# Row sums over 32 block numbers a load and one-hots by per-tile scalars in a four-layer graph network

**Profile.** How to read it: one execution, slowest core, us unless ns; L and a number is a source line. 1 busy time by engine, 2 the same in 40 slices (tenths; PEclk the granted TensorE clock), 3 DMA queues, 4 the chain that set the end, 5 groups by cost and what they waited for, 6 DMA issues and landing times.

```text
span 15095.4 us, 185623 instructions
## 1 busy us (share of the span) xinstructions
PE 5825.8 (39%) x43035; PEld 4810.4 (32%) x43140; DVE 6332.0 (42%) x22208; ACT 2070.9 (14%) x8809; POOL 10253.4 (68%) x10600
## 2 busy tenths in 40 slices
PE   7101003555644111112521111157888884444442
PEld 3000002333333000002421111136787884444442
DVE  9101104667754000002611111125777775665666
ACT  0000000000002111110000000014566662000000
POOL 4777777777773777775077777725777773777774
PEclk9555555768755555555555555558999996555555
DMA  4444448111123111112311111134555555333334
GB/s 109 127 126 139 126 140 68 52 50 52 52 52 59 46 46 46 46 46 60 85 22 19 19 19 19 19 41 109 127 130 129 130 130 98 80 80 80 80 80 81
DMA packets 1400727, 1138.35 MB, mean 75 GB/s; under 512 B 445658, under 2 KB 1261153, under 8 KB 1400001
## 3 DMA queue, kind: packets, MB, share of 16 engines
q0 software_dynamic: 335264, 554.74, 16.9%
q1 hardware_dynamic: 1049351, 567.53, 16.1%
q10 hardware_dynamic: 15778, 12.82, 0.3%
HBM read 871.70 MB, written 262.57 MB: 75 GB/s over the span
## 4 chain that ended last, share of the span: by engine, by line
POOL 55%; issue 19%; PE 5%; DVE 3%; DMA 2%; ACT 1%; DVEq 0%; SPq 0%; ACTq 0%; POOLq 0%
POOL work L792 44%; POOL rows_b L807 11%; DVE work L1836 1%; PE ps L1231 1%; PE ps L1275 0%; PE ps L1274 0%; PE ps L1349 0%; DMA work<-edges_a 0%; DVE work L1804 0%; PE ps L1273 0%; PE ps L1351 0%; PE ps L1350 0%; DMA work<-q_tab,pay_a 0%; DVE work L1750 0%; PE ps L1200 0%
## 5 line engine op out<-in xcount | busy, mean ns | idle before, releaser
L792 POOL DMA_INDIRECT work<-q_tab,pay_a x1760 | 1696.8, 964 | 917.2 <-issue 532.5
L792 POOL DMA_INDIRECT work<-h_tab,pay_a x1760 | 1670.9, 949 | 738.1 <-issue 536.1
L792 POOL DMA_INDIRECT work<-z_tab,work x1760 | 1769.2, 1005 | 539.2 <-issue 535.4
L792 POOL DMA_INDIRECT work<-in_x_dram,pay_a x1760 | 1717.4, 976 | 545.5 <-issue 535.7
L807 POOL DMA_INDIRECT rows_b<-work,big x1760 | 1687.1, 959 | 540.1 <-issue 536.4
L760 POOL DMA_INDIRECT edges_a<-work x1660 | 1624.6, 979 | 566.4 <-issue 508.3
L1572 DVE TENSOR_TENSOR big<-big,ps 128x128 f32 (+1 forms) x5280 | 1497.5, 284 | 967.6 <-PE ps L1098 564.5
L1817 DVE TENSOR_SCALAR work<-work,iota_p 128x512 bf16<-128x512 bf16 (+1 forms) x1320 | 559.2, 424 | 2423.9 <-PE ps L1211 1991.4
L1575 DVE TENSOR_TENSOR work<-iota,work 128x512 bf16<-128x512 f32 (+1 forms) x880 | 606.4, 689 | 2034.7 <-PE ps L1245 2034.7
L1098 PE MATMUL ps<-work 128*128 128x128 f32 x3520 | 760.0, 383 | 1682.2 <-DMA work<-in_x_dram,pay_a 1355.3
L1387 PE MATMUL ps<-work 128*128 128x129 f32 x3520 | 916.8, 441 | 1243.0 <-DVE work L1564 1239.0
(11 more groups left out here) (332 smaller groups left out, 12147.9 us busy)
## 6 DMA issues: line engine op xcount, KB each, us to landing
work<-lo_rows SPq DMA_DIRECT2D x1320, 128.0 KB
work<-edges_a SPq DMA_DIRECT2D x440, 256.0 KB
work<-in_edge_attr_dram SPq DMA_DIRECT2D x166, 640.0 KB
rows_b<-work SPq DMA_DIRECT2D x80, 550.0 KB
work<-rows_b SPq DMA_DIRECT2D x110, 400.0 KB, 3.2
work<-in_x_dram,pay_a POOLq DMA_INDIRECT x1760
rows_b<-work,big POOLq DMA_INDIRECT x1760
work<-z_tab,work POOLq DMA_INDIRECT x1760
```

Of the source, the lines that this page charges most:

```text
L792: pool.indirect_dma_start(out=ring[:, at:at + width], out_offset=None, in_=table, in_offset=bass.IndirectOffsetOnAxis(ap=pay[:, e, 1:2], a ...
```

**Old kernel.**

| | us |
|---|---|
| median of 3 runs | 15107.23 (15099.97 to 15110.89) |
| profiled execution, its own time | 15097.36 |
| its span, first to last instruction | 15095.4 |
| POOL busy | 10253.4 (68%) |
| DVE busy | 6332.0 (42%) |
| PE busy | 5825.8 (39%) |
| ACT busy | 2070.9 (14%) |

**Computes.**

```
L0: feat_neigh = segment_sum(weight * x[dst], src);  branch(x) + branch(feat_neigh)   # linear, relu, norm
L1: twice: agg = segment_sum(x[src], dst); h = relu((x + agg) @ W1 + b1); bn; h @ W2 + b2; bn; leaky
L2: msg = relu(norm([x[src], x[dst], attr] @ W + b)); out = segment_sum(msg, src)
L3: h = x @ K; score from h[src], h[dst]; out = segment_sum(h[dst] * alpha, src)
```

**Change tried.**

- Placement of sort A: five parts of at most 512 columns instead of four of up to 591, so that a step takes one PSUM bank; eight buffers of compares (eq_p) and eight banks instead of four pairs; the copies follow the compares by DEEP = 6 steps, not two.
- The self branch's roots on ACT come every fifth group from 82 on, not every third from 84 on; the table is stored at group 154, not 132.
- Pass 1: DVE adds a group's sums three groups later, not two; sort B's histogram compares have four buffers, not two; its placement copies come one lap later.
- Message scatter: eight turned one-hots and eight PSUM banks, instead of two and four.
- Row sums (chunk_sums): PE loads 32 block numbers for two chunks at once, waits once a chunk for all its one-hots, and the ring of one-hots has eight groups instead of four.
- Second gathers: POOL's ring has five chunks (80 tiles) instead of eight groups (32 tiles) and is waited for once a chunk; DVE copies a chunk's 16 positions to lo_chunk and makes the one-hots with one bf16 tensor_scalar a tile, in a ring of eight groups; PE loads 16 block numbers and waits for the chunk's gathers once. The later passes' semaphore counts are adapted (last_got).

The diff's core:

```diff
-        PARTS = ((0, 160), (160, 480), (480, 1070), (1070, COLS))
+        PARTS = ((0, 160), (160, 500), (500, 1010), (1010, 1520), (1520, COLS))
+        DEEP = 6
...
-            gathers(p2, z_tab, H3, pay_b_i, p2.mm, 2 * GROUPS, rows_h)
+            for c in range(TILES // CHUNK):
+                if c >= 5:
+                    pool.wait_ge(p2.mm, 2 * GROUPS + (c - 4) * (CHUNK // G))
+                for j in range(CHUNK):
+                    at, e = (c % 5 * CHUNK + j) * H3, c * CHUNK + j
+                    pool.indirect_dma_start(out=rows_h[:, at:at + H3], out_offset=None, in_=z_tab,
+                                            in_offset=bass.IndirectOffsetOnAxis(ap=pay_b_i[:, e, 1:2], axis=0)).then_inc(got[c % 5], 16)
...
-                if s % 3 == 0 and 84 <= s < 84 + 3 * NSTEPS:
-                    act.wait_ge(own.var, (s - 84) // 3 + 1)
+                if s % 5 == 2 and 82 <= s < 82 + 5 * NSTEPS:
+                    act.wait_ge(own.var, (s - 82) // 5 + 1)
...
-                if s == 132:
+                if s == 154:
...
-            def chunk_sum(s, k, u):
+            def chunk_sums(s, k, u):
+                bl = load_blocks(ONLY_PE, blk_b, s, 2 * CHUNK)
+                for h in range(2):
+                    c = 2 * s + h
+                    pe.wait_ge(s1.oh, c * 4 + (GROUPS + 4))
+                    pe.sem_inc(begun, 1)
+                    for n in range(CHUNK // G):
+                        for j in range(G):
+                            for f in range(3):
+                                m = pe.matmul(ps_flat[:, bass.ds(bl[h * CHUNK + n * G + j] * H, H)], lhsT=onehot_h[:, 4 * h + n, j],
+                                              rhs=chunk[:, (2 * k + h) % 5, n * G + j, f * H:(f + 1) * H], start=False, stop=True, skip_group_check=True)
+                        m.then_inc(s1.mm, 1)
...
+            def gather_sum(s, k, u):
                 bl = load_blocks(ONLY_PE, blk_b, s, CHUNK)
+                pe.wait_ge(got[k % 5], u * (32 * CHUNK) + (2 * per_pass + (k // 5 + 1) * (16 * CHUNK)))
...
-                wait(dve, s1.mm, s + (GROUPS - 3))
+                wait(dve, s1.mm, s + (GROUPS - 7))
...
             def gathered_onehot(s, k, u):
-                wait(dve, p2.mm, s + (2 * GROUPS - 3))
-                plain_onehot(p2, k, pay_b[:, bass.ds(s * G, G), 0:1], onehot_h)
+                c = k // 4
+                if k % 4 == 0:
+                    dve.tensor_copy(lo_chunk[:, c % 5, :], pay_b[:, bass.ds(u * (10 * CHUNK) + c * CHUNK, CHUNK), 0]).then_inc(p2.pst, 1)
+                    dve.wait_ge(p2.pst, u * 10 + (GROUPS + c + 1))
+                wait(dve, p2.mm, s + (2 * GROUPS - 7))
+                for j in range(G):
+                    ins = dve.tensor_scalar(onehot_h[:, k % 8, j], iota_h[:, :], lo_chunk[:, c % 5, k % 4 * G + j:k % 4 * G + j + 1], None, ALU.is_equal)
+                ins.then_inc(p2.oh, 1)
```

More of the change, by code:

```diff
@@ L498, in gnn_program @@
         HIST, SCAN, PLACE = 56, 152, 176
-        PARTS = ((0, 160), (160, 480), (480, 1070), (1070, COLS))
+        PARTS = ((0, 160), (160, 500), (500, 1010), (1010, 1520), (1520, COLS))
+        DEEP = 6
         PLACED = len(PARTS) * NB
         FILLED = 16 * ((TILES - COLS) // FILL_A)
-        assert all(a % SG == 0 and b - a <= 2 * BANK for a, b in PARTS)
+        assert all(a % SG == 0 and b - a <= BANK for a, b in PARTS)
         def blocks_of(table, s):
@@ L890, in message_out @@
                 wait(act, got[k], u * (16 * G) + z1.got0)
-                act.activation(message[:, k, :, 0:H3], ps[:, k % 4, 0:G * H3].rearrange("p (j f) -> p j f", f=H3), ACT.Copy).then_inc(z1.staged, 1)
+                act.activation(message[:, k, :, 0:H3], ps[:, k, 0:G * H3].rearrange("p (j f) -> p j f", f=H3), ACT.Copy).then_inc(z1.staged, 1)
                 act.activation(message[:, k, :, H3:H3 + 3], pb_a[:, bass.ds(s * G, G), :], ACT.Copy).then_inc(z1.staged, 1)
@@ L1041, in _ @@
                     pe.wait_ge(o.eqp, q + 1)
-                    wait(pe, o.took, q - 3)
-                    for c, at in enumerate(range(a, b, BANK)):
-                        to, cols = ps[:, 2 * (q % 4) + c, 0:min(BANK, b - at)], slice(at, min(at + BANK, b))
-                        pe.matmul(to, lhsT=before_h[:, :], rhs=eq[:, q % 4, cols], start=True, stop=False)
-                        pe.matmul(to, lhsT=row_of[:, s, :], rhs=base_lo[:, cols], start=False, stop=False)
-                        m = pe.matmul(to, lhsT=row_of[:, s, :], rhs=base_hi[:, cols], start=False, stop=True)
-                    m.then_inc(o.pos, 1)
+                    wait(pe, o.took, q - 7)
+                    to = ps[:, q % 8, 0:b - a]
+                    pe.matmul(to, lhsT=before_h[:, :], rhs=eq_p[:, q % 8, 0:b - a], start=True, stop=False)
+                    pe.matmul(to, lhsT=row_of[:, s, :], rhs=base_lo[:, a:b], start=False, stop=False)
+                    pe.matmul(to, lhsT=row_of[:, s, :], rhs=base_hi[:, a:b], start=False, stop=True).then_inc(o.pos, 1)
             pe.wait_ge(o.ranked, len(PARTS) + 2)
@@ L1207, in z_of @@
                 pe.wait_ge(z1.oht, s + 1)
-                wait(pe, z1.staged, 2 * s - 6)
+                wait(pe, z1.staged, 2 * s - 14)
                 pe.sem_inc(begun, 1)
                 for j in range(G):
-                    m = pe.matmul(ps[:, k % 4, j * H3:(j + 1) * H3], lhsT=onehot_th[:, k % 2, j * P:(j + 1) * P], rhs=z3_flat[:, bass.ds(bl[j] * H3, H3)], start=True, stop=True)
+                    m = pe.matmul(ps[:, k, j * H3:(j + 1) * H3], lhsT=onehot_th[:, k, j * P:(j + 1) * P], rhs=z3_flat[:, bass.ds(bl[j] * H3, H3)], start=True, stop=True)
                 m.then_inc(z1.smm, 1)
@@ L1462, in take_place @@
                     dve.tensor_copy(pos_a[:, a:b], pos_f[:, a:b]).then_inc(o.ranked, 1)
-            for q in range(PLACED + 2):
+            for q in range(PLACED + DEEP):
                 if q < PLACED:
@@ L1467, in _ @@
                     s = q % NB
-                    wait(dve, o.took, q - 3)
-                    dve.tensor_scalar(eq[:, q % 4, a:b], hi_h[:, a:b], iota[:, s:s + 1], None, ALU.is_equal).then_inc(o.eqp, 1)
-                if q >= 2:
-                    take_place(q - 2)
+                    wait(dve, o.took, q - 7)
+                    dve.tensor_scalar(eq_p[:, q % 8, 0:b - a], hi_h[:, a:b], iota[:, s:s + 1], None, ALU.is_equal).then_inc(o.eqp, 1)
+                if q >= DEEP:
+                    take_place(q - DEEP)
             dve.wait_ge(o.ranked, len(PARTS) + 1)
@@ L1598, in hist_b @@
             def hist_b(r, k):
-                dve.wait_ge(o.hist, r + (NB - 1))
-                dve.tensor_scalar(eq_b[:, k, :], hi_b, iota[:, bass.ds(r, 1)], None, ALU.is_equal).then_inc(o.eqh, 1)
+                dve.wait_ge(o.hist, r + (NB - 3))
+                dve.tensor_scalar(eq_h[k], hi_b, iota[:, bass.ds(r, 1)], None, ALU.is_equal).then_inc(o.eqh, 1)
             def place_b(r, k):
@@ L1695, in _ @@
             END = PLACE + 2 * NB
-            for s in range(END - 4, END + 1):
-                if s < END:
-                    place_lap(s, s % RING, s // RING)
-                else:
-                    group(s)
-                    take_b(2 * NB - 1, 1, 1)
-            group(END + 1)
+            for s in range(END - 4, END):
+                place_lap(s, s % RING, s // RING)
+            for h in range(2):
+                group(END + h)
+                take_b(2 * NB - 2 + h, (NB - 1) % 2, h)
             dve.wait_ge(o.took, PLACED + 2 * NB)
@@ L1727, in _ @@
             laps(dve, (END + 20) // RING, GROUPS // RING, sum_step)
-            for s in range(GROUPS, GROUPS + 2):
+            for s in range(GROUPS, GROUPS + 3):
                 group(s)
@@ L1823, in turn @@
             def turn(s, k, u):
-                wait(dve, z1.smm, s - 1)
-                turned_onehot(z1, k, u, onehot_th[:, k % 2])
+                wait(dve, z1.smm, s - 7)
+                turned_onehot(z1, k, u, onehot_th[:, k])
             run_steps(dve, GROUPS, RING, 0, turn)
```

68 lines of the change are left out of this document (29 added, 39 removed).

**Predicted.** POOL's indirect DMAs were taken to bound all stages but the row sums, where PE sets the pace; +2 (placement), 0, -104 (row sums), -93 (second gathers), +1.5 (tail) gave -193.5 us, a median of 14914, range 14875 to 15000.

**After the run.** Faster: a run takes 1.2% less time than it did.

The changed kernel takes 14906.96 us (median of 4 runs, 14900.13 to 14921.36) against 15103.6 us of the kernel before (4 runs, 15090.97 to 15110.89): ratio 0.9875, 95% interval 0.9863 to 0.9887. The forecast was 14914. Between the two profiled executions the span falls from 15095.4 to 14898.2 us, by 197.2.

A forecast was written before the change was run, and what follows sets the result against it.

**What to carry to other kernels.**

Where POOL's indirect DMAs set the pace, find those that are longer than the median and look which DVE instruction is running when they start and how much of it is left; exchanging one tensor_tensor of 0.69 us for four tensor_scalars of 0.25 saved 60 ns on each of 1760 gathers here, although it took slightly more DVE time. Don't judge such a disturbance by DVE's busy share, and try the very instruction: copies in eight short pieces were worse than in one. On PE, a wait on a counter between short matmuls, with its register work and increment, costs a quarter of a microsecond even where nothing is waited for, so wait for several groups at once, as far as the ring lets the other engine run ahead (here half the ring of eight groups).

**What the runs showed that was not expected.**

- An indirect DMA on POOL that starts while DVE runs an instruction on SBUF alone takes longer by what is left of that instruction, less 0.10 to 0.13 us: 0.35 for 0.47 left (tensor_tensor), 0.31 for 0.41 (tensor_scalar), 0.45 for 0.56 (f32 copy). A tensor_tensor with an input in PSUM and 0.56 us left costs nothing (0.94), nor does one from SBUF that begins 0.31 us behind the gather (0.94).
- Eight copies of 128 columns in 1.17 us make one gather 1.93 us long; sixteen bf16 tensor_scalars of 128 columns in 2.69 us add at most 0.09 to one (1032 ns). One difference is in the rows: an f32 copy also stretches a gather that is already under way (1.27 us, begun 0.48 behind it). Why it does stays open. Their pace doesn't tell: a short copy comes every 0.15 us, a one-hot every 0.163 to 0.168. No kernel here tried a copy of bf16, a tensor_scalar with a constant in place of the column, or four short tensor_tensors.
- A load of block numbers into PE's registers takes 0.334, 1.104 and 2.133 us for 4, 16 and 32 numbers: 64 ns each and some 80 beside.
